# Gated linear attention: q and k from one product, four state updates in four column groups, four state products in four row groups, and a new order

## The chip, the cores and the metric

One core of one Trainium2 chip. The metric is the device time of one execution in microseconds (us). TensorE is called PE here, VectorE DVE, ScalarE ACT, GpSimd POOL; SP issues the loads.

## The reference

Four layers run one after the other on 2048 tokens of width 512. Only the first, a gated linear attention, is touched:

```python
def step(S, xs):
    q_t, k_t, v_t, g_t = xs
    S = jnp.exp(g_t)[:, :, None] * S + k_t[:, :, None] * v_t[:, None, :]
    o_t = jnp.einsum('bk,bkv->bv', q_t, S)
    return (S, o_t)
...
q = x @ Wq.T                       # 512 -> K = 32
k_sig = sigmoid(x @ Wk.T)          # 512 -> K = 32
q = silu(q) * SCALE
gf = log_sigmoid(-k_sig)           # the decay is exp(gf) = sigmoid(-k_sig)
o = _gla(q, k_sig, x, gf)          # the state S is 32 x 512
go = o @ Wog.T + x @ Wig.T
rms = o * rsqrt(mean(o * o) + EPS) * g_weight
return rms * go * sigmoid(go)
```

The input is layer-normed first, and the output is added to the residual and layer-normed for the next layer. After it come a 16-expert feed-forward with a shared expert, a linear attention, and a layer on 256 chosen tokens. All of it is in float32.

## The kernel before

The attention runs over four blocks (n = 0 to 3) of four tiles (i = 0 to 3) of 128 tokens. Within a tile the recurrence is turned into matrix products, with running products of the decay over sub-blocks of 32 tokens. Every engine has its own queue, in an order written out by hand, and the queues meet at semaphores. Eight PSUM banks of 128x512 are there: banks 0 to 3 gather `go` of the block's four tiles, banks 4 to 7 are a ring. `Ring` hands the ring's banks out in the order of the list `tasks`; a product may start when the bank's last user has drained it.

In each block PE does, in this order:

- q product and k product (L443): the 32 columns of Wq, and of Wk, are stored four times over in `w_qk`, so that each product gives a full 128-row tile with q (or k) in all four groups of 32 rows. Four matmuls each.
- `project_in` (L400) for the four tiles: x times Wig, into `go`.
- it waits for `features`, the DVE chain below; then AT (L455, L456), the scores inside each tile, and KST (L460), the turned keys.
- `turn_x` (L430): the transposes of the next block's input, which wait for `normalise_rows` (L518) on DVE.
- for each tile `update` (L406; the tile's key-value product U, 32 rows of a bank), `output` (L412 the inner part, L414 the part of the state, `qx` rows 96 to 127 times `state` rows 96 to 127), and, some steps later, `turn` (L422, transposes of o) and `project_out` (L392, o times Wog into `go`).

In the trace each float32 matmul is two passes: a group written x16 is eight matmuls.

DVE does in each block `features` (L525 to L569): the scan for the running products (L527), their reciprocal (L528), q times its sigmoid (L531), twelve tiny copies and products that make the tables `cq` and `ck` (L547 to L558), two scalings (L559, L560) and the four scaled operands `qd`, `kd`, `qx`, `kx` (L563). Then it normalises the next block, masks the scores (L603), copies KST (L609), and makes the four state steps:

```python
dve.scalar_tensor_tensor(state[96:128, (t + 1) % 2, :], state[96:128, t % 2, :],
                         ck[96:128, 4 * i:4 * i + 1], bank(("U", n, i))[96:128, :],
                         ALU.mult, ALU.add).then_inc(s["state_out"], 1)
```

Among the steps stand `row_stats` of a later block (L506, L508) and `post` for each tile (L577 scale, L580 gate, L583 multiply, L585 add, L586 and L587 statistics), and last the second layer norm of the block (L639), for which POOL makes the reciprocal root (L304, L306). POOL makes one for each tile's `post` too, `rr`, behind that of `row_stats`.

ACT does the sigmoids of k (L361), of its negative (L362, the decay) and of q (L363), copies the turned input (L352), copies o and squares it (L331, L332; `o_out`), copies the turned o (L339; `ot_out`) and takes the sigmoid of `go` (L347; `sg_out`). The tile `o` has two buffers, so `o_out` of tile t waits for `og_out` (L577) of tile t-2.

Behind the fourth block PE goes on with transposes for the router (L220) and the shared expert (L682, L694).

Of the kernel before, what the change touches and what calls it, by code (L numbers as in the profile page):

```python
# [15 lines left out]
P = 128  # L16
# [24 lines left out]
for _name, _w in (("ident", P), ("causal", P), ("before", P), ("ones", P), ("own", 16), ("cq", 16), ("ck", 16),  # L41
                  ("expert", NE), ("rank", NE), ("restart", NT * NE), ("decay", NT),
                  ("neghalf", NT), ("addmask", 3 * P), ("earlier", P), ("slot", SEL),
                  ("number", 2 * NT)):
    _AT[_name] = (_n, _n + _w)
    _n += _w
# [4 lines left out]
def constants():  # L51
# [23 lines left out]
    cq[g == 3, :, 0] = 1  # L75
    put("own", own)
    put("cq", cq)
    put("ck", ck)
    put("expert", np.broadcast_to(np.arange(NE), (P, NE)))
# [160 lines left out]
def gated_linear_attention(k):  # L240
# [3 lines left out]
    w_qk, w_og, w_ig, gw = put(KT, 2 * P), put(KT, D), put(KT, D), put(D)  # L244
# [3 lines left out]
    ksig, decay, qsig, starts, prod, inv, qs = (put(BW) for _ in range(7))  # L248
# [9 lines left out]
    cq, ck, own = c(k, "cq"), c(k, "ck"), c(k, "own")  # L258

    tasks = [("xT", 0, j) for j in range(KT)]  # L260
    for n in range(NB):
        tasks += [("q", n), ("k", n), ("AT", n), ("KST", n)]
        if n + 1 < NB:
            tasks += [("xT", n + 1, j) for j in range(KT)]
        tasks += [("U", n, 0), ("o", n, 0), ("U", n, 1), ("o", n, 1), ("oT", n, 0), ("U", n, 2), ("o", n, 2),
                  ("oT", n, 1), ("U", n, 3), ("o", n, 3), ("oT", n, 2), ("oT", n, 3)]
# [5 lines left out]
             features att_out kst_out state_out o_out square_out rr_out ot_out go_full go_empty sg_out sg_used  # L272
# [6 lines left out]
    with nc.Block() as block:  # L279
# [19 lines left out]
        def _(pool):  # L299
# [14 lines left out]
            for n in range(NB):  # L314
                if n + 2 < NB:
# [9 lines left out]
        def _(act):  # L325
            def o_out(n, i):
                t = n * BT + i
                if t >= 2:
                    act.wait_ge(s["og_out"], t - 1)
                ring.full(act, ("o", n, i))  # L330
                act.activation(o[:, i % 2, :], bank(("o", n, i)), ACT.Copy).then_inc(s["o_out"], 1)  # L331
# [25 lines left out]
            for n in range(NB):  # L357
                ring.full(act, ("k", n))
                if n:
                    act.wait_ge(s["features"], n)  # L360
                act_done(act, act.activation(ksig, bank(("k", n)), ACT.Sigmoid))  # L361
                act.activation(decay, ksig, ACT.Sigmoid, scale=-1.0).then_inc(s["decay_out"], 1)  # L362
                act.activation(qsig, bank(("q", n)), ACT.Sigmoid).then_inc(s["qsig_out"], 1)  # L363
# [19 lines left out]
        def _(pe):  # L383
# [19 lines left out]
            def update(n, i):  # L403

                ring.free(pe, ("U", n, i))
                pe.matmul(bank(("U", n, i))[96:128, :], kst[:, i, :], xn[n % 2][:, i, :],  # L406
                          start=True, stop=True).then_inc(ring.filled, 1)

            def output(n, i):
                t = n * BT + i  # L410
                ring.free(pe, ("o", n, i))
                pe.matmul(bank(("o", n, i)), att[:, i, :], xn[n % 2][:, i, :], start=True, stop=False)  # L412
                pe.wait_ge(s["state_out"], t + 1)
                pe.matmul(bank(("o", n, i)), qx[96:128, i * P:(i + 1) * P], state[96:128, t % 2, :],  # L414
                          start=False, stop=True).then_inc(ring.filled, 1)

            def turn(n, i):
# [3 lines left out]
                for j in range(KT):  # L421
                    mm = pe.transpose(bank(("oT", n, i))[:, j * P:(j + 1) * P], o[:, i % 2, j * P:(j + 1) * P], ident)  # L422
# [12 lines left out]
            for n in range(NB):  # L435
                if n == 0:
                    pe.wait_ge(s["w_qk_in"], 16)
                for h, what in enumerate("qk"):
                    ring.free(pe, (what, n))
                    for j in range(KT):  # L440
                        if h == 0:
                            pe.wait_ge(ring.empty(("xT", n, j)), ring.at[("xT", n, j)] // 4 + 1)
                        mm = pe.matmul(bank((what, n)), w_qk[:, j, h * P:(h + 1) * P], xnt[n % 2][:, j, :],  # L443
                                       start=(j == 0), stop=(j == KT - 1))
                    mm.then_inc(ring.filled, 1)
# [49 lines left out]
        def _(dve):  # L495
# [26 lines left out]
            def features(n):  # L522
# [4 lines left out]
                done(dve.tensor_tensor_scan(prod, decay, starts, 0.0, ALU.mult, ALU.add))  # L527
                dve.reciprocal(inv, prod)  # L528
                ring.full(dve, ("q", n))
                dve.wait_ge(s["qsig_out"], n + 1)  # L530
                ins = dve.scalar_tensor_tensor(qs, bank(("q", n)), float(DK) ** -0.5, qsig, ALU.mult, ALU.mult)  # L531
                ins.then_inc(ring.empty(("q", n)), 1)
                dve.sem_inc(ring.empty(("k", n)), 1)

# [6 lines left out]
                def q_(g, b):  # L541
                    return q3[g * SUB:(g + 1) * SUB, :, b]

# [3 lines left out]
                dve.tensor_copy(q_(0, 3), whole(0, 2))  # L547
                dve.tensor_copy(q_(3, 1), whole(3, 0))
# [5 lines left out]
                dve.tensor_tensor(q_(3, 2), q_(3, 1), whole(3, 1), ALU.mult)  # L554
                done(dve.tensor_tensor(k_(3, 2), k_(3, 3), whole(3, 2), ALU.mult))
                dve.tensor_tensor(q_(3, 3), q_(3, 2), whole(3, 2), ALU.mult)
                done(dve.tensor_tensor(k_(3, 1), k_(3, 2), whole(3, 1), ALU.mult))
                done(dve.tensor_tensor(k_(3, 0), k_(3, 1), whole(3, 0), ALU.mult))  # L558
                dve.tensor_tensor(qs, qs, prod, ALU.mult)  # L559
                done(dve.tensor_tensor(ksig, ksig, inv, ALU.mult))  # L560
# [6 lines left out]
                scaled(kd, ksig, own)  # L567
                scaled(qx, qs, cq)
                scaled(kx, ksig, ck).then_inc(s["features"], 1)  # L569

            def post(n, i):
# [5 lines left out]
                dve.scalar_tensor_tensor(og, o[:, i % 2, :], rr[:, i:i + 1], gw, ALU.mult,  # L577
# [16 lines left out]
            dve.memset(state[96:128, 0, :], 0.0).then_inc(s["state_out"], 1)  # L594
# [3 lines left out]
            for n in range(NB):  # L598
# [17 lines left out]
                def step(i):  # L616

                    t = n * BT + i
                    ring.full(dve, ("U", n, i))
                    dve.scalar_tensor_tensor(state[96:128, (t + 1) % 2, :], state[96:128, t % 2, :],  # L620
                                             ck[96:128, 4 * i:4 * i + 1], bank(("U", n, i))[96:128, :],
                                             ALU.mult, ALU.add).then_inc(s["state_out"], 1)
                    dve.wait_ge(s["state_out"], t + 2)
                    dve.sem_inc(ring.empty(("U", n, i)), 1)
# [1648 lines left out]
```

## Time and profile before

| | |
|---|---|
| median of 3 runs | 1225.67 us |
| lowest and highest | 1222.52 and 1226.68 us |
| span of the profiled execution | 1221.1 us |
| PE busy | 1118.1 us (92% of the span) |
| DVE busy | 488.3 us (40%) |
| ACT busy | 291.8 us (24%) |
| POOL busy | 221.5 us (18%) |
| the four attention blocks | 18.95 to 238.64 us of the span |

The span is 4.6 us below the median of the runs; that difference is taken to stay. A busy engine is one with an instruction in flight; matmuls overlap, so a group's busy time is a little longer than the time to the next group's start.

### The profile page before, as it was taken

The numbers are of one execution on the slowest core, as the hardware profiler recorded it, in microseconds if no ns is written. First come the engines' busy times: TensorE is split into PE (matmuls) and PEld (weight loads), VectorE is DVE, ScalarE is ACT, GpSimd is POOL, SyncE is SP. The second block draws the span as 40 slices with busy tenths as digits, with TensorE's granted clock in tenths as the row PEclk, the third lists the DMA queues.
The fourth block names the chain that finished last, engine by engine and source line by source line (L and its number), as shares of the span: only waits on it lengthen the run. The fifth ranks groups of instructions, "written<-read, shape, count | busy, mean of one in ns | idle before, by whom it ended". The sixth has DMA issues, their size and how long they took to land. (4 is left out here: it accounts for less than half of the span.)

```text
span 1221.1 us, 11019 instructions
## 1 busy us (share of the span) xinstructions
PE 1118.1 (92%) x3892; PEld 643.9 (53%) x3892; DVE 488.3 (40%) x962; ACT 291.8 (24%) x581; POOL 221.5 (18%) x234
## 2 busy tenths in 40 slices
PE   4999999999989999999999999999896429898998
PEld 2444444434437777777754455454342228774775
DVE  4575747525410000000006673602478746664100
ACT  2212131441002212222211111121672512343100
POOL 0101000100540000000023464431266310000000
PEclk9999999999999999999999999999899659999999
DMA  9600000030364665555533022000023454332340
GB/s 364 246 1 0 1 1 0 1 147 1 133 244 152 215 215 191 194 184 191 190 142 116 10 70 58 11 0 9 0 82 144 188 186 136 104 104 86 120 153 20
DMA packets 37293, 134.53 MB, mean 110 GB/s; under 512 B 4305, under 2 KB 4305, under 8 KB 34433
## 3 DMA queue, kind: packets, MB, share of 16 engines
q1 hardware_dynamic: 27088, 106.37, 24.5%
q0 software_dynamic: 5664, 18.35, 4.4%
q10 hardware_dynamic: 4496, 9.25, 1.9%
q8 instruction: 24, 0.39, 0.1%
q14 instruction: 21, 0.16, 0.0%
HBM read 95.95 MB, written 38.28 MB: 110 GB/s over the span
## 5 line engine op out<-in xcount | busy, mean ns | idle before, releaser
L1008 PE MATMUL ps<-arena 128*128 128x256 f32 (+1 forms) x768 | 170.6, 382 | 0.7 <-ACT arena L1044 0.7
L1008 PEld LDWEIGHTS ps<-arena 128*128 128x128 f32 (+1 forms) x768 | 140.4, 183 | 34.5 <-issue 7.2
L1078 DVE TENSOR_TENSOR arena<-ps,arena 128x256 f32<-128x256 f32 (+1 forms) x48 | 20.3, 423 | 246.0 <-ACT arena L1052 246.0
L1274 PE MATMUL ps<-xnt,arena 128*128 128x512 f32 x256 | 111.8, 592 | 0.0
L1969 PE MATMUL ps<-arena,xnt 128*128 128x256 f32 x448 | 102.7, 387 | 4.1 <-DVE arena L2126 2.8
L1969 PEld LDWEIGHTS ps<-arena,xnt 128*128 128x128 f32 x448 | 86.4, 194 | 20.3 <-issue 5.8
L1115 POOL DMA_INDIRECT arena<-expert_out,small x32 | 34.5, 1080 | 285.0 <-DMA expert_out<-arena 275.9
L1021 PE MATMUL ps<-arena 128*128 128x512 f32 (+1 forms) x192 | 85.1, 592 | 0.0
L682 PE MATMUL ps<-xnt,arena 128*128 128x512 f32 (+1 forms) x192 | 83.3, 593 | 0.0
L1274 PEld LDWEIGHTS ps<-xnt,arena 128*128 128x128 f32 x256 | 48.0, 190 | 57.4 <-issue 57.4
L1567 PE MATMUL ps<-arena 128*128 128x512 f32 x128 | 65.2, 654 | 13.6 <-DVE rows L1611 10.2
L392 PE MATMUL ps<-arena 128*128 128x512 f32 x128 | 59.0, 610 | 1.4 <-ACT arena L339 1.3
L1134 DVE SCALAR_TENSOR_TENSOR rows<-arena,small,rows 128x512 f32<-128x512 f32 x32 | 52.8, 1651 | 16.2 <-DMA arena<-expert_out,small 15.5
L682 PEld LDWEIGHTS ps<-xnt,arena 128*128 128x128 f32 (+1 forms) x192 | 34.6, 181 | 46.7 <-issue 46.6
L1267 PE MATMUL ps<-arena,xnt 128*128 128x512 f32 x128 | 55.6, 592 | 0.0
L400 PE MATMUL ps<-arena,xnt 128*128 128x512 f32 x128 | 55.6, 592 | 0.0
L1021 PEld LDWEIGHTS ps<-arena 128*128 128x128 f32 (+1 forms) x192 | 35.3, 190 | 38.5 <-issue 34.6
L1052 ACT ACTIVATE arena<-ps 128x256 f32<-128x256 f32 (+1 forms) x48 | 18.4, 383 | 147.1 <-PE ps L1008 147.1
L1567 PEld LDWEIGHTS ps<-arena 128*128 128x128 f32 x128 | 25.6, 208 | 51.4 <-issue 26.6
L823 POOL DMA_INDIRECT expert_in<-rows,small x32 | 31.4, 981 | 79.1 <-DVEq L873 69.6
L304 POOL TENSOR_SCALAR small<-small 128x1 f32<-128x1 f32 (+1 forms) x24 | 5.7, 239 | 219.4 <-ACT arena L332 88.2
L694 PE MATMUL ps<-arena 128*128 128x512 f32 (+1 forms) x96 | 41.9, 592 | 0.0
(296 smaller groups left out, 1486.8 us busy)
## 6 DMA issues: line engine op xcount, KB each, us to landing
arena<-in_w_expert_dram SPq DMA_DIRECT2D x16, 2176.0 KB, 9.2
xnt<-in_chunks_dram SPq DMA_DIRECT2D x48, 512.0 KB, 3.5
rows_kept<-rows SPq DMA_DIRECT2D x4, 2050.0 KB, 6.8
expert_in<-arena SPq DMA_DIRECT2D x1, 8192.0 KB, 34.8
arena<-expert_in SPq DMA_DIRECT2D x16, 512.0 KB, 10.4
expert_out<-arena ACTq DMA_DIRECT2D x16, 512.0 KB, 10.1
rows<-in_x_dram SPq DMA_DIRECT2D x4, 1024.0 KB, 16.2
out_dram<-arena SPq DMA_DIRECT2D x16, 256.0 KB, 2.0
```

Source lines behind the costliest of these rows:

```text
L392: mm = pe.matmul(ps[:, i, :], ot[:, i % 2, j, :], w_og[:, j, :], start=False, stop=(j == KT - 1))
L400: pe.matmul(ps[:, i, :], xnt[n % 2][:, j, i * P:(i + 1) * P], w_ig[:, j, :], start=(j == 0), stop=False)
L682: mm = pe.matmul(k.ps[0:FROWS[m], inner.bank((what, n, m)), :], up[:, j, lo:lo + FROWS[m]], k.x2nt[n][:, j, :], start=(j == 0), stop=(j == ...
L694: mm = pe.matmul(k.ps[:, outer.bank(("down", n, i)), :], k.h_shared[n % 2][0:FROWS[m], m, i * P:(i + 1) * P], down[0:FROWS[m], m, :], star ...
L1008: mm = pe.matmul(ps[0:FROWS[m], up_bank[m], h * CAP:(h + 1) * CAP], up[:, j, lo:lo + FROWS[m]], k.xet[:, j, :], start=(j == 0), stop=(j == ...
L1021: mm = pe.matmul(ps[:, down_bank[a], :], k.he[0:FROWS[m], m, a * P:(a + 1) * P], down[0:FROWS[m], m, :], start=(m == 0), stop=(m == FM - 1))
L1115: pool.indirect_dma_start(out=k.taken[q % 8], out_offset=None, in_=k.expert_out[:, :], in_offset=bass.IndirectOffsetOnAxis(ap=k.take[slot] ...
L1134: dve.scalar_tensor_tensor(x, k.taken[q % 8], k.weight[slot][:, t:t + 1], x, ALU.mult, ALU.add).then_inc(k.combined["taken_used"], 1)
L1267: mm = pe.matmul(bank(("Q", n, m)), w_q[:, j, m * P:(m + 1) * P], xnt[n % 2][:, j, :], start=(j == 0), stop=(j == KT - 1))
L1274: mm = pe.matmul(bank((what, n, i)), xnt[n % 2][:, j, i * P:(i + 1) * P], w[:, j, :], start=(j == 0), stop=(j == KT - 1))
L1567: mm = pe.matmul(bank(("out", n, i)), out_t[n % 2][:, m, i * P:(i + 1) * P], kvo[:, m, :], start=(m == 0), stop=(m == KT - 1))
L1969: mm = pe.matmul(bank((what, i))[:, hh * SEL:(hh + 1) * SEL], chunk(what, i)[:, j, hh * P:(hh + 1) * P], ht[:, j, :], start=(j == 0), stop ...
```

## The change

- The q and k products become one: `w_qk` is half as wide (Wq twice, Wk twice), rows 0 to 63 of the result hold q, rows 64 to 127 hold k. ACT takes the sigmoid of k twice, into both halves of `ksig`; DVE makes `qs` in two instructions, one for each half.
- `update` makes all four U products of a block at once, tile i into rows 32i to 32i+31 of one bank. The state lives in row group i for tile i; a DVE step reads group i and writes group i+1. `outputs` makes the four inner products, then the four state products, tile i from row group i of `qst` and `state`.
- `qst` (q scaled by the product of the decays from the block's tile start) and `tile_decay` need prefix products in a table `pre`: POOL makes them (`prefixes`), and POOL also makes `kd` in DVE's place. DVE's tiny instructions drop from twelve to nine. `qx` is made on 96 rows.
- The reciprocal moves behind the tiny instructions, and q's part behind the reciprocal and `k_scaled`.
- `project_in` of tile 3 moves from before the wait for `features` to behind the outputs. `turn` 0 and 1 stand behind it, and then `project_out` 0 to 3 with `turn` 2 and 3 between them.
- `o` has four buffers. All four state steps stand together on DVE, then `row_stats`, then the four `post`.
- `starts`, `prod`, `inv`, `qst` lie in a part of `xnt` that is not used at that time.

```diff
-    w_qk, w_og, w_ig, gw = put(KT, 2 * P), put(KT, D), put(KT, D), put(D)
+    w_qk, w_og, w_ig, gw = put(KT, P), put(KT, D), put(KT, D), put(D)
...
-    o, ot, sg = put(2, D), put(2, KT, P), put(2, D)
+    o, ot, sg = put(BT, D), put(2, KT, P), put(2, D)
+    tile_decay = put(BT)
...
-        tasks += [("q", n), ("k", n), ("AT", n), ("KST", n)]
+        tasks += [("qk", n), ("AT", n), ("KST", n)]
         if n + 1 < NB:
             tasks += [("xT", n + 1, j) for j in range(KT)]
-        tasks += [("U", n, 0), ("o", n, 0), ("U", n, 1), ("o", n, 1), ("oT", n, 0), ("U", n, 2), ("o", n, 2),
-                  ("oT", n, 1), ("U", n, 3), ("o", n, 3), ("oT", n, 2), ("oT", n, 3)]
+        tasks += [("U", n)] + [("o", n, i) for i in range(BT)] + [("oT", n, i) for i in range(BT)]
...
+            def prefixes(n):
+                pool.wait_ge(s["products"], n + 1)
+                if n:
+                    pool.wait_ge(s["qst_out"], n)
+                    pool.wait_ge(s["state_out"], n * BT + 1)
+                end = prod.rearrange("p (c b t) -> p c b t", b=4, t=SUB)[:, :, :, SUB - 1]
+                pre3 = pre.rearrange("p (c b) -> p c b", b=4)
+                pool_done(pool, pool.tensor_copy(pre3[:, :, 1], end[:, :, 0]))
+                pool_done(pool, pool.tensor_tensor(pre3[:, :, 2], pre3[:, :, 1], end[:, :, 1], ALU.mult))
+                pool_done(pool, pool.tensor_tensor(pre3[:, :, 3], pre3[:, :, 2], end[:, :, 2], ALU.mult))
+                pool.tensor_tensor(tile_decay, pre3[:, :, 3], end[:, :, 3], ALU.mult).then_inc(s["prefixes"], 1)
+                pool.wait_ge(s["k_scaled"], n + 1)
+                pool.tensor_tensor(kd.rearrange("p (c t) -> p c t", t=SUB),
+                                   ksig.rearrange("p (c t) -> p c t", t=SUB), wide(own, SUB),
+                                   ALU.mult).then_inc(s["kd_out"], 1)
...
+                act.activation(ksig[k_rows, :], b[k_rows, :], ACT.Sigmoid)
+                act_done(act, act.activation(ksig[q_rows, :], b[k_rows, :], ACT.Sigmoid))
                 act.activation(decay, ksig, ACT.Sigmoid, scale=-1.0).then_inc(s["decay_out"], 1)
-                act.activation(qsig, bank(("q", n)), ACT.Sigmoid).then_inc(s["qsig_out"], 1)
+                act.activation(qsig[q_rows, :], b[q_rows, :], ACT.Sigmoid).then_inc(s["qsig_out"], 1)
                 if n + 1 < NB:
                     xt_out(n + 1)
                 o_out(n, 0)
                 o_out(n, 1)
+                o_out(n, 2)
                 ot_out(n, 0)
-                o_out(n, 2)
+                o_out(n, 3)
                 ot_out(n, 1)
                 sg_out(n, 0)
-                o_out(n, 3)
                 ot_out(n, 2)
...
+            def update(n):
+                ring.free(pe, ("U", n))
+                for i in range(BT):
+                    mm = pe.matmul(bank(("U", n))[i * DK:(i + 1) * DK, :], kst[:, i, :], xn[n % 2][:, i, :],
+                                   start=True, stop=True)
+                mm.then_inc(ring.filled, 1)
+            def outputs(n):
+                for i in range(BT):
+                    ring.free(pe, ("o", n, i))
+                    pe.matmul(bank(("o", n, i)), att[:, i, :], xn[n % 2][:, i, :], start=True, stop=False)
+                pe.wait_ge(s["qst_out"], n + 1)
+                for i in range(BT):
+                    g = slice(i * DK, (i + 1) * DK)
+                    pe.wait_ge(s["state_out"], n * BT + i + 1)
+                    pe.matmul(bank(("o", n, i)), qst[g, i * P:(i + 1) * P], state[g, n % 2, :],
+                              start=False, stop=True).then_inc(ring.filled, 1)
...
-                for i in range(BT):
+                for i in range(BT - 1):
                     project_in(n, i)
+                pe.wait_ge(s["kd_out"], n + 1)
                 pe.wait_ge(s["features"], n + 1)
...
-                update(n, 0)
-                output(n, 0)
-                update(n, 1)
-                output(n, 1)
+                update(n)
+                outputs(n)
+                project_in(n, 3)
                 turn(n, 0)
-                update(n, 2)
-                output(n, 2)
                 turn(n, 1)
                 project_out(n, 0)
-                update(n, 3)
-                output(n, 3)
                 turn(n, 2)
                 project_out(n, 1)
                 turn(n, 3)
...
+                done(dve.reciprocal(inv, prod))
+                dve.tensor_tensor(ksig, ksig, inv, ALU.mult).then_inc(s["k_scaled"], 1)
+                ring.full(dve, ("qk", n))
+                dve.wait_ge(s["qsig_out"], n + 1)
+                b = bank(("qk", n))
+                for rows_ in (q_rows, k_rows):
+                    ins = dve.scalar_tensor_tensor(qs[rows_, :], b[q_rows, :], float(DK) ** -0.5, qsig[q_rows, :],
+                                                   ALU.mult, ALU.mult)
+                done(ins)
+                dve.sem_inc(ring.empty(("qk", n)), 1)
+                done(dve.tensor_tensor(qs, qs, prod, ALU.mult))
...
                 scaled(qd, qs, own)
-                scaled(kd, ksig, own)
-                scaled(qx, qs, cq)
-                scaled(kx, ksig, ck).then_inc(s["features"], 1)
+                scaled(kx, ksig, ck)
+                scaled(qx[0:96, :], qs[0:96, :], cq[0:96, :]).then_inc(s["features"], 1)
+                dve.wait_ge(s["prefixes"], n + 1)
+                scaled(qst, qs, pre).then_inc(s["qst_out"], 1)
...
-                step(0)
-                step(1)
-                step(2)
+                ring.full(dve, ("U", n))
+                for i in range(BT):
+                    step(i)
+                dve.sem_inc(ring.empty(("U", n)), 1)
                 if n + 2 < NB:
                     row_stats(n + 2)
-                post(n, 0)
-                step(3)
-                post(n, 1)
-                post(n, 2)
-                post(n, 3)
+                for i in range(BT):
+                    post(n, i)
```

## Rows read from the trace of the kernel before

**Rows 1.** Each engine's busy us in five stretches, then granted clock, DMA share, GB/s.

```profile
18.95:75.21 56.26, 53.40 (x158) 23.48 (x157) 33.30 (x66) 14.25 (x29) 5.92 (x12) 1.00 0.56 218
75.21:133.16 57.95, 55.09 (x157) 24.04 (x156) 36.22 (x70) 12.94 (x27) 5.93 (x12) 0.97 0.00 1
133.16:186.38 53.22, 53.17 (x157) 23.56 (x156) 33.06 (x62) 13.05 (x27) 4.14 (x10) 1.00 0.00 0
186.38:238.64 52.26, 51.35 (x142) 21.78 (x140) 31.22 (x58) 10.98 (x23) 4.15 (x10) 1.00 0.00 0
238.64:360.09 121.45, 116.20 (x334) 51.25 (x332) 45.65 (x98) 25.24 (x40) 32.60 (x34) 1.00 0.29 111
```

**Rows 2.** PE's instructions in order, block 1: start us, us, line, forms, passes.

```profile
82.08 13.90 PE L400 MATMUL ps<-arena,xnt 128*128 128x512 f32 x32
95.81 0.38 PE L455 MATMUL ps<-arena 128*128 128x128 f32 x2
...
98.05 1.97 PE L430 MATMUL ps<-con,arena 128*128 128x128 f32 x16
99.94 1.05 PE L406 MATMUL ps<-arena 128*32 128x512 f32 x2
100.92 1.12 PE L412 MATMUL ps<-arena 128*128 128x512 f32 x2
101.98 1.12 PE L414 MATMUL ps<-arena 32*128 32x512 f32 x2
```

**Rows 3.** The same, block 2: `project_out` of tile 1.

```profile
175.33 3.60 PE L392 MATMUL ps<-arena 128*128 128x512 f32 x8
```

**Rows 4.** ACT's instructions in order, block 1.

```profile
82.28 0.60 ACT L361 ACTIVATE arena<-ps 128x512 f32<-128x512 f32 x1 [6.27 <-PE ps L443]
82.91 0.63 ACT L362 ACTIVATE arena<-arena 128x512 f32<-128x512 f32 x1
...
103.19 0.60 ACT L331 ACTIVATE arena<-ps 128x512 f32<-128x512 f32 x1 [2.39 <-PE ps L414]
...
104.17 0.20 ACT L332 ACTIVATION_READ_ACCUMULATOR arena<-ps 128x1 f32 x1
```

**Rows 5.** DVE's instructions in order, from block 0's tail through block 1.

```profile
76.39 0.68 DVE L580 TENSOR_TENSOR arena<-ps,arena 128x512 f32<-128x512 f32 x1
...
80.99 1.92 DVE L639 TENSOR_SCALAR rows<-rows,small 128x512 f32<-128x512 f32 x4 [1.41 <-POOL small L306]
83.57 0.18 DVE L525 COPY arena<-arena 128x16 f32<-128x16 f32 x1 [0.66 <-ACT arena L362]
...
85.20 3.35 DVE L528 RECIPROCAL arena<-arena 128x512 f32<-128x512 f32 x1
88.47 0.63 DVE L531 SCALAR_TENSOR_TENSOR arena<-ps,arena 128x512 f32<-128x512 f32 x1
...
90.90 0.69 DVE L559 TENSOR_TENSOR arena<-arena 128x512 f32<-128x512 f32 x1
...
92.22 2.50 DVE L563 TENSOR_TENSOR arena<-arena,con 128x512 f32<-128x512 f32 x4
94.64 1.91 DVE L518 TENSOR_SCALAR arena<-rows,small 128x512 f32<-128x512 f32 x4
...
107.78 0.76 DVE L620 SCALAR_TENSOR_TENSOR arena<-arena,con,ps 32x512 f32<-32x512 f32 x1 [2.91 <-PE ps L406]
108.76 2.88 DVE L506 BATCH_NORM_STATS2 small<-rows 128x6 f32<-128x512 f32 x4 [0.22 <-DVE arena L620]
```

**Rows 6.** Groups by line and shape: POOL's 128x512 product (busy us, mean ns).

```profile
L1210 POOL TENSOR_TENSOR arena<-arena 128x512 f32<-128x512 f32 x16 | 20.3, 1266 | 65.7 <-ACT arena L1234 65.7
```

**Rows 7.** PE from the start of a short idle: us, busy, granted clock.

```profile
64.70:76.70 12.00, 9.14 (x25) 1.00 0.00 0
121.00:133.00 12.00, 9.16 (x20) 0.86 0.00 1
```

**Rows 8.** The same, from the start of a long idle.

```profile
355.10:367.90 12.80, 7.16 (x23) 0.73 0.87 336
858.50:870.50 12.00, 7.60 (x10) 0.72 0.00 0
919.20:931.20 12.00, 7.49 (x26) 0.86 0.49 197
1124.00:1137.00 13.00, 8.30 (x30) 0.74 0.13 40
```

More of the change, by code:

```diff
@@ L40 @@
 _n = 0
-for _name, _w in (("ident", P), ("causal", P), ("before", P), ("ones", P), ("own", 16), ("cq", 16), ("ck", 16),
+for _name, _w in (("ident", P), ("causal", P), ("before", P), ("ones", P), ("own", 16), ("cq", 16), ("ck", 16), ("pre", 16),
                   ("expert", NE), ("rank", NE), ("restart", NT * NE), ("decay", NT),
@@ L78, in constants @@
     put("ck", ck)
+    first = np.zeros((P, BT, 4))
+    first[:, :, 0] = 1
+    put("pre", first)
     put("expert", np.broadcast_to(np.arange(NE), (P, NE)))
@@ L247, in gated_linear_attention @@
     xnt = [put_x(KT, BW) for _ in range(2)]
-    ksig, decay, qsig, starts, prod, inv, qs = (put(BW) for _ in range(7))
+    put_x.at = 3 * KT * BW
+    starts, prod, inv, qst = (put_x(BW) for _ in range(4))
+    ksig, decay, qsig, qs = (put(BW) for _ in range(4))
     qd, kd, qx, kx = (put(BW) for _ in range(4))
     att, kst, state = put(BT, P), put(BT, DK), put(2, D)
-    o, ot, sg = put(2, D), put(2, KT, P), put(2, D)
+    o, ot, sg = put(BT, D), put(2, KT, P), put(2, D)
+    tile_decay = put(BT)
     og, gated, junk = put(D), put(D), put(D)
@@ L271, in gated_linear_attention @@
     s = sems(k, "gla", """w_qk_in w_og_in w_ig_in gw_in ln_stats ln_rstd ln_out xnt_out decay_out qsig_out
-             features att_out kst_out state_out o_out square_out rr_out ot_out go_full go_empty sg_out sg_used
+             products prefixes k_scaled kd_out features qst_out att_out kst_out state_out o_out square_out rr_out ot_out go_full go_empty sg_out sg_used
              og_out ln2_stats ln2_rstd ln2_out zero_out zeros_in""")
@@ L327, in o_out @@
                 t = n * BT + i
-                if t >= 2:
-                    act.wait_ge(s["og_out"], t - 1)
+                if n:
+                    act.wait_ge(s["og_out"], t - BT + 1)
                 ring.full(act, ("o", n, i))
-                act.activation(o[:, i % 2, :], bank(("o", n, i)), ACT.Copy).then_inc(s["o_out"], 1)
+                act.activation(o[:, i, :], bank(("o", n, i)), ACT.Copy).then_inc(s["o_out"], 1)
                 act.activation(junk, bank(("o", n, i)), ACT.Square,
@@ L437, in _ @@
                     pe.wait_ge(s["w_qk_in"], 16)
[L438 to L445, printed above, removed]
+                ring.free(pe, ("qk", n))
+                for j in range(KT):
+                    pe.wait_ge(ring.empty(("xT", n, j)), ring.at[("xT", n, j)] // 4 + 1)
+                    mm = pe.matmul(bank(("qk", n)), w_qk[:, j, :], xnt[n % 2][:, j, :],
+                                   start=(j == 0), stop=(j == KT - 1))
+                mm.then_inc(ring.filled, 1)
                 if n == 0:
                     pe.wait_ge(s["w_ig_in"], 16)
-                for i in range(BT):
+                for i in range(BT - 1):
                     project_in(n, i)
+                pe.wait_ge(s["kd_out"], n + 1)
                 pe.wait_ge(s["features"], n + 1)
@@ L526, in features @@
                 done(dve.memset(first, 0.0))
[L527 to L533, printed above, removed]
+                dve.tensor_tensor_scan(prod, decay, starts, 0.0, ALU.mult, ALU.add).then_inc(s["products"], 1)
+                dve.wait_ge(s["products"], n + 1)
                 end = prod.rearrange("p (c b t) -> p c b t", b=4, t=SUB)[:, :, :, SUB - 1]
@@ L593, in _ @@
             dve.memset(starts, 0.0)
-            dve.memset(state[96:128, 0, :], 0.0).then_inc(s["state_out"], 1)
+            dve.memset(state[0:DK, 0, :], 0.0).then_inc(s["state_out"], 1)
             normalise_rows(0)
@@ L618, in step @@
                     t = n * BT + i
-                    ring.full(dve, ("U", n, i))
-                    dve.scalar_tensor_tensor(state[96:128, (t + 1) % 2, :], state[96:128, t % 2, :],
-                                             ck[96:128, 4 * i:4 * i + 1], bank(("U", n, i))[96:128, :],
+                    here, there = (slice(g * DK, (g + 1) * DK) for g in (i, (i + 1) % BT))
+                    dve.scalar_tensor_tensor(state[there, (t + 1) // BT % 2, :], state[here, n % 2, :],
+                                             tile_decay[here, i:i + 1], bank(("U", n))[here, :],
                                              ALU.mult, ALU.add).then_inc(s["state_out"], 1)
                     dve.wait_ge(s["state_out"], t + 2)
-                    dve.sem_inc(ring.empty(("U", n, i)), 1)
-                step(0)
-                step(1)
-                step(2)
+                ring.full(dve, ("U", n))
+                for i in range(BT):
+                    step(i)
+                dve.sem_inc(ring.empty(("U", n)), 1)
                 if n + 2 < NB:
                     row_stats(n + 2)
-                post(n, 0)
-                step(3)
-                post(n, 1)
-                post(n, 2)
-                post(n, 3)
+                for i in range(BT):
+                    post(n, i)
                 dve.wait_ge(s["ln2_rstd"], n + 1)
```

38 lines of the change are left out of this document (11 added, 27 removed).

## The prediction

> **What bounds the kernel now.** I read the busy shares by stage first, then PE's and DVE's instructions in order. In the four blocks PE is busy for 51.35 to 55.09 us of 52.26 to 57.95 us [rows 1]; blocks 0 and 1 hold 2.86 us of idle each, where `turn` 3 and `project_out` 2 wait for `o_out` behind POOL's late `rr`, and block 1 also a stretch at half clock. DVE is busy for 31 to 36 us, ACT for 11 to 14, and no block moves much data. PE is the bound, and behind the blocks it stays busy for 116.20 of 121.45 us [rows 1], with the router's chain hung between its own steps. So time that leaves the blocks leaves the kernel, provided that PE still starts each block's products at once. That is what the reader is to watch in DVE: a block begins on PE at 75.21, but DVE ends the block before only at 82.91 (80.99 + 1.92) and hands over its last operand at 94.72 (92.22 + 2.50) [rows 5], 1.1 us before PE asks at 95.81 [rows 2]. The chain beside PE is nearly as long as PE's own cover.
>
> **The parts, step by step.** Let Q be PE's start of a block and G its start of AT.
>
> *One q and k product.* A pass of 512 columns takes 13.73 / 32 = 0.43 us (82.08 to 95.81) [rows 2]. Two products are 16 passes, 6.87 us (75.21 to 82.08); one is 3.43. Off PE: 3.43 us a block, before any wait.
>
> *The wait for `features`.* Before G PE now has the product and three `project_in`: 3.43 + 3 x 3.43 = 13.7 us. DVE's chain S to the end was 94.72 - 83.57 = 11.15 us [rows 5]. Now: start to reciprocal 1.63 (85.20 - 83.57); nine tiny instructions at the pace of the twelve (from 88.47 + 0.55 to 90.90 is 1.88, so 0.16 each), 1.5; reciprocal 3.4; k scaled 0.6; q in two halves, 0.55 + 0.63 + 0.15 for the wait on a PSUM reader, 1.3; q scaled 0.7; three operands at 0.605 to 0.69, 1.9. Sum 11.1: what goes to POOL is paid back by the second half of q. The halved partition count saves nothing, I take it, since the state step on 32 rows takes 0.76 us, as much as a full tile's [rows 5].
>
> S starts at the later of two. The decay: ACT began 0.20 us after PE's next group [rows 2, 4], 0.50 more for the second sigmoid, then 0.63 and 0.66, so Q + 3.43 + 1.99 = Q + 5.4. DVE's own tail: the last gate (L580) began at Q + 1.18 and the tail ended at Q + 7.7 [rows 5]. Its place hardly moves, since it follows the last `project_out` through ACT: each tile's `post` takes 3.9 us of DVE and `project_out` with a `turn` 3.9 of PE. Before, a decay at Q + 8.3 hid it. So S is Q + 5.4 in block 0, which has no tail ahead, and Q + 7.75 in blocks 1 to 3; G is S + 11.1, Q + 16.55 and Q + 18.85. PE stands idle for 2.8 us in block 0 and for 5.1 us in each other. This wait takes the place of the product saved.
>
> *POOL.* `kd` is one 128x512 product, 1.27 us [rows 6]. It begins at S + 7.2 and is asked for at S + 11.1, so it costs nothing; it would cost from 3.9 us on. Its four small ones have from S + 1.6 to S + 7.2; a pair of them on 128x4 cost DVE 1.41 us of waiting ahead of L639 [rows 5], so four take some 2.8 us and are hidden too. DVE still makes `qst`, 0.6 us, ahead of `normalise_rows` (94.64 + 1.91 was 1.8 us behind `features` [rows 5]): `turn_x` can start at G + 2.55 where PE is there at G + 2.24 (98.05 - 95.81 [rows 2]). 0.3 us.
>
> *Updates and state products.* `turn_x` is 1.89 us, so U starts at G + 4.44 (block 3, without it, at G + 3.17). Before, an update takes 0.98, an inner product 1.06, a state product 1.05: two passes and 0.12 to 0.20 for the change of shape [rows 2]; 12.3 us a block. Kept together, each kind pays that once. What the groups of four give no row shows. Bounds: nothing overlaps, 3.55 us for the U products and 3.64 for the state products; or all four run at once, 0.98 and 1.05. I take the case between. The two passes of one product need the same strip and can't run together, and PE takes its queue in order, so pass two of tile i can only run beside pass one of tile i+1: eight passes in five slots, 2.27 and 2.35 us.
>
> *The steps on DVE.* A step is 0.98 us (108.76 - 107.78 [rows 5]). The four stand behind the last U, and the inner product of tile 3 needs U's bank, drained after the fourth. U ends at G + 6.71, the bank is free at G + 10.8; PE has had its three inner products since G + 9.3 and waits 1.5 us. Tile 3: 0.86 + 0.2, G + 11.85; state products to G + 14.05; `project_in` 3 to G + 17.5; `turn` 0 to G + 18.1. ACT's copy and square take 1.3 us a tile (103.19 to 104.37, and 0.1 [rows 4]); three are done by G + 16.7, covered by `project_in` 3. The turned tile is copied by G + 18.85, when `project_out` 0 starts: 3.43 + 0.49, then 186.38 - 175.33 = 11.05 for the rest [rows 1, 3], 14.97. The next block starts at G + 33.8. The four buffers of o and the posts at the end remove the 2.86 us waits: `rr` is there by about G + 16.5, asked for at G + 23.
>
> *Sum.* Block 0: 16.55 + 33.8 = 50.4. Blocks 1 and 2: 52.7 each. Block 3: 51.4. In all 207.1 against 238.64 - 18.95 = 219.7, which is 12.6 us less.
>
> *The clock.* Behind an idle PE the granted clock tends to 0.5 (1.2 of 2.4 GHz) for some us. Long idles, 3.5 to 5 us, are four: in all the clock fell. Their means over 12 to 13 us are 0.72 to 0.86 [rows 8], that is (1 - mean) x 2 x length = 3.4, 6.7, 6.8 and 6.9 us at half, and half of it lost: 3.0 us on average. Idles of 2.2 to 2.9 us are four: two had no dip, two one of 3.4 us (0.86 of 12 us) [rows 7]; 0.85 us on average. So blocks 1 to 3 lose 3.0, less the 0.3 wait that it covers, 2.65 each, and block 0 0.85: 8.8 us. Net gain 12.6 - 8.8 = 3.8 us, 1217.3 us of span, and 1221.9 by the median. The clock bounds: dips from 3.4 to 6.9 us, cost 4.2 to 11.2, gain 8.4 to 1.4.
>
> *Weighed by a page.* The inner order of passes is what I chose without a row. The Trainium skill's "TensorE: Matmul & The Clock Gate", part 3 (Packing small matmuls), says two things: four row tiles of 512 columns measured 3.07 times as fast, and matmuls start and end strictly in queue order. No run here shows either yet. By the first alone, as an estimate, four products take 3.44 / 3.07 = 1.1 us, close to the full overlap below; by the second the case between follows, since each product here is two passes.
>
> **Rivals.**
> 1. *Full overlap.* The strips take both passes of all four products at once: U 0.98, state 1.05 us. U ends at G + 5.4, the bank frees at G + 9.55, state products end at G + 11.65, `project_out` 0 at G + 16.5; period from G 31.5. Blocks sum to 197.7, 22.0 less, with the clock 13.2 less: 1212.5. For it: nothing in the rows forbids it. Against: none shows two matmuls in the array at once.
> 2. *No overlap* (slower). U 3.55, state 3.64 us. The bank is free at G + 12.05, state products end at G + 16.7, `project_out` 0 at G + 21.35; period from G 36.3. Sum 217.0, 2.7 less, with the clock 6.1 more: 1231.8. Grouping then only delays: the DVE steps no longer run under PE's products. It decides the sign alone: with the clock's 8.8 us, the overlap must save over 1.5 us a block, of 2.6 in the case between. For it: passes stand one behind the other at 0.43 us everywhere. The same happens if the change does not do what it says.
> 3. *The clock stays up* at a 5 us idle: every case 8.0 us better. Against it all four rows [rows 8]. I give it little, inside the others.
>
> **How the numbers follow.** Overlap between 0.4, full 0.25, none 0.35. The likeliest gives 1221.9, its own range 1217 to 1225. The whole range reaches from full overlap (1212.5, a little less with short dips) to none (1231.8): 1209 to 1232. A measurement tells 0.3%, 3.7 us, from no change. Faster: all of full, and a little over half of the case between, 0.47. Slower: none with all but the shortest dips, 0.25. The rest, 0.28.
>
> **What would show it.** PE idle of about 5 us before AT in blocks 1 to 3, released by DVE's `features`, and about 2.8 in block 0. Half clock behind it. The spacing between U passes: 0.43, or starts in pairs, or all in under 1 us. A wait of 1.5 us ahead of the fourth inner product, on DVE's steps. `turn` without the old wait on `o_out`. Wrong would make it: passes that overlap otherwise; a DVE tail that ends earlier or a chain that is shorter than 11.1 us on half tiles; POOL slowing DVE where they share time; and waits behind 360 us that move with the blocks' end.

## The result and the profile after

| | before | after |
|---|---|---|
| median of 4 runs | 1224.95 us | 1208.61 us |
| lowest to highest | 1222.52 to 1226.68 us | 1205.58 to 1213.85 us |
| span of the profiled execution | 1221.1 us | 1209.1 us |

The ratio is 0.9861, with a 95% interval from 0.9832 to 0.9891: 1.4% faster, 16.3 us by the medians. Forecast were 3.8 us.

First the stages. Each engine's busy time in the four blocks, in the router and shared expert behind them, and in the rest; then granted clock, DMA share, GB/s:

```profile
18.98:70.30 51.32, 47.48 (x150) 23.76 (x150) 33.40 (x64) 15.22 (x29) 7.76 (x17) 0.93 0.60 234
70.30:121.05 50.75, 44.94 (x149) 22.57 (x148) 36.51 (x68) 13.62 (x28) 7.78 (x17) 0.97 0.00 0
121.05:171.78 50.73, 44.93 (x150) 22.44 (x149) 33.37 (x60) 13.62 (x28) 6.10 (x15) 0.97 0.00 1
171.78:223.91 52.13, 46.14 (x133) 21.93 (x132) 31.56 (x56) 11.55 (x24) 6.10 (x15) 0.87 0.00 1
223.91:345.35 121.44, 116.20 (x334) 51.27 (x332) 45.66 (x98) 25.23 (x40) 32.58 (x34) 1.00 0.29 111
345.35:1209.10 863.75, 788.59 (x2936) 498.96 (x2936) 300.94 (x597) 212.06 (x432) 167.55 (x150) 0.95 0.34 118
```
The blocks begin at 18.98 and end at 223.91: 51.32, 50.75, 50.73 and 52.13 us, 204.9 in all, where they were 56.26, 57.95, 53.22 and 52.26, 219.7 in all [rows 1]. That is 14.8 us less. PE was busy for 51 to 55 us of each; now it is for 45 to 47.5, and its granted clock is 0.93, 0.97, 0.97 and 0.87 where it was 1.00, 0.97, 1.00 and 1.00: lower in all but the second. The next stage takes 121.44 us as before, so the blocks' gain is carried whole to 345.35 (360.09 before).

Behind that the profiled execution gives 2.7 us back: 863.75 us where it was 861.01. One place holds it, an idle with a half-clock stretch behind it. First the kernel before, then the changed one, at the same q product of the last layer (start us, us, passes, idle before it and its releaser):

```profile
1060.84 3.71 PE L1969 MATMUL ps<-arena,xnt 128*128 128x256 f32 x16 [2.76 <-DVE arena L2126]
```
```profile
1045.65 6.69 PE L1989 MATMUL ps<-arena,xnt 128*128 128x256 f32 x16 [2.76 <-DVE arena L2146]
```
The same 16 passes behind the same 2.76 us of idle took 3.71 us at full clock and 6.69 at half. This belongs to the execution and not to the change. The experiments below leave this part of the kernel alone, and behind the same idle the same product took 3.71 us in the first, second, third and sixth, 5.11 in the seventh, 6.74 in the fourth and 6.68 in the eighth. The four runs of the changed kernel lie 8.3 us apart.

PE in block 1, in order of time:

```profile
73.73 10.46 PE L426 MATMUL ps<-arena,xnt 128*128 128x512 f32 x24
89.25 0.76 PE L485 MATMUL ps<-arena 128*128 128x128 f32 x2 [5.06 <-issue]
...
93.16 1.97 PE L461 MATMUL ps<-con,arena 128*128 128x128 f32 x16
95.06 1.06 PE L433 MATMUL ps<-arena 128*32 128x512 f32 x8
96.05 2.84 PE L440 MATMUL ps<-arena 128*128 128x512 f32 x6
99.39 1.12 PE L440 MATMUL ps<-arena 128*128 128x512 f32 x2 [0.49 <-DVEq L651]
100.44 1.14 PE L445 MATMUL ps<-arena,xnt 32*128 32x512 f32 x8
101.51 3.70 PE L426 MATMUL ps<-arena,xnt 128*128 128x512 f32 x8
105.05 1.04 PE L453 MATMUL ps<-con,arena 128*128 128x128 f32 x8
106.34 3.70 PE L418 MATMUL ps<-arena 128*128 128x512 f32 x8 [0.25 <-ACT arena L362]
```
Against the kernel before [rows 2]: the third `project_in` ends near 84.0, and AT waits 5.06 us. The four U products start at 95.06 and end at 96.05, 0.99 us for eight passes. The three inner products follow without a gap, the fourth waits 0.49 us. The four state products take 1.07 us (100.44 to 101.51). The idle ahead of `project_out` 0 is 0.25 us.

How the U passes lie shows in narrow slices of their time: us, busy, and how many of them are in flight:

```profile
95.06:95.16 0.10, 0.10 (x4) 1.00 0.00 0
...
95.46:95.56 0.10, 0.10 (x8) 1.00 0.00 0
...
95.86:95.96 0.10, 0.10 (x4) 1.00 0.00 0
```
Four passes are in flight at the start and four at the end, with eight counted in the slices between: the first passes of all four products run side by side, then their second passes. (The overlap of 0.16 us between the two is the modelled end of a pass, here as everywhere.)

DVE from the last gate of block 0 to the steps of block 1:

```profile
71.46 0.68 DVE L603 TENSOR_TENSOR arena<-ps,arena 128x512 f32<-128x512 f32 x1
...
76.06 1.92 DVE L659 TENSOR_SCALAR rows<-rows,small 128x512 f32<-128x512 f32 x4 [1.41 <-POOL small L311]
77.89 0.18 DVE L550 COPY xnt<-arena 128x16 f32<-128x16 f32 x1
...
81.02 3.35 DVE L572 RECIPROCAL xnt<-xnt 128x512 f32<-128x512 f32 x1
...
85.02 1.37 DVE L578 SCALAR_TENSOR_TENSOR arena<-ps,arena 64x512 f32<-64x512 f32 x2
...
87.26 1.89 DVE L585 TENSOR_TENSOR arena<-arena,con 128x512 f32<-128x512 f32 x3
...
96.19 3.08 DVE L643 SCALAR_TENSOR_TENSOR arena<-arena,ps 32x512 f32<-32x512 f32 x4 [2.16 <-PE ps L433]
99.50 2.88 DVE L531 BATCH_NORM_STATS2 small<-rows 128x6 f32<-128x512 f32 x4 [0.22 <-DVE arena L643]
```
These answer to the DVE rows of before [rows 5]. The last gate starts at Q + 1.16 (71.46 - 70.30), the tail ends at 77.98, Q + 7.7, and `features` begins at once, at 77.89, where it used to wait 0.66 us for the decay. The chain ends at 89.15. The four steps take 3.08 us and the next instruction starts 3.31 us after the first of them. POOL's part:

```profile
79.55 0.19 POOL L321 COPY con<-xnt 128x4 f32<-128x4 f32 x1 [3.52 <-DVE xnt L552]
...
80.39 0.20 POOL L324 TENSOR_TENSOR arena<-con,xnt 128x4 f32<-128x4 f32 x1
85.18 1.05 POOL L326 TENSOR_TENSOR arena<-arena,con 128x512 f32<-128x512 f32 x1 [4.58 <-DVE arena L573]
```
The four small ones are done at 80.59, and `kd` takes 1.05 us and ends at 86.23, 2.9 us before the chain does.

### The profile page after: what moved, and what is told of

Its sections match the earlier page's. It is cut to its first block and busy times, and to the rows that moved or that the text cites. A ratio compares the mean times of both kernels' runs of the same rounds, so it can differ in the third digit from the quotient of the medians.

```text
span 1209.1 us, 10964 instructions
## 1 busy us (share of the span) xinstructions
PE 1091.7 (90%) x3860; PEld 644.4 (53%) x3860; DVE 488.3 (40%) x954; ACT 294.4 (24%) x585; POOL 229.3 (19%) x254
## 5 line engine op out<-in xcount | busy, mean ns | idle before, releaser
L1989 PE MATMUL ps<-arena,xnt 128*128 128x256 f32 x448 | 106.0, 396 | 4.4 <-DVE arena L2146 2.8
L1989 PEld LDWEIGHTS ps<-arena,xnt 128*128 128x128 f32 x448 | 88.8, 200 | 21.4 <-issue 5.8
L426 PEld LDWEIGHTS ps<-arena,xnt 128*128 128x128 f32 x128 | 24.0, 190 | 31.7 <-issue 31.7
## 6 DMA issues: line engine op xcount, KB each, us to landing
arena<-expert_in SPq DMA_DIRECT2D x16, 512.0 KB, 10.4
expert_out<-arena ACTq DMA_DIRECT2D x16, 512.0 KB, 10.2
```

The source lines that it names most:

```text
L426: pe.matmul(ps[:, i, :], xnt[n % 2][:, j, i * P:(i + 1) * P], w_ig[:, j, :], start=(j == 0), stop=False)
L1989: mm = pe.matmul(bank((what, i))[:, hh * SEL:(hh + 1) * SEL], chunk(what, i)[:, j, hh * P:(hh + 1) * P], ht[:, j, :], start=(j == 0), stop ...
```

## The experiments

Each is an edit of the changed kernel, but for the fifth. Every time stands against its own runs of the kernel before: a median of 1224.68 us for the first four and 1224.03 us for the others.

**1. U products in one strip.**

```diff
-    mm = pe.matmul(bank(("U", n))[i * DK:(i + 1) * DK, :], kst[:, i, :], ...
+    mm = pe.matmul(bank(("U", n))[0:DK, :], kst[:, i, :], ...
...
-    tile_decay[here, i:i + 1], bank(("U", n))[here, :],
+    tile_decay[here, i:i + 1], bank(("U", n))[0:DK, :],
```

> The changed kernel, but all four U products of a block go to rows 0 to 31 of the bank, so that they share one strip of columns; the state steps read those rows, and the state is not the reference's. Same instructions, same sizes. Theory (all eight passes of four strips run at once, 0.99 us for the group in the profile of the changed kernel): the group now takes 3.5 us, the bank is free 2.5 us later, each block is 2.5 us longer, 10 us over four blocks, near 1219 us. Rival (passes overlap in pairs only, or the trace shows overlap that is not there and the time came from elsewhere): 5 us longer, or no change.

Measured: 1217.44 us, ratio 0.9940 (0.9919 to 0.9960), 8.8 us above the changed kernel. The U group and the start of the inner products on PE:

```profile
96.58 3.65 PE L433 MATMUL ps<-arena 128*32 128x512 f32 x8
100.16 2.84 PE L440 MATMUL ps<-arena 128*128 128x512 f32 x6
```
Eight passes now take 3.58 us to the next group (96.58 to 100.16), one behind the other. The four different strips are what made them 0.99 us, and this is worth 2.6 us a block in the order of time, 10.4 in all, where the medians show 8.8; the runs of the two kernels spread over 3.6 and 8.3 us.

**2. State products from one row group.**

```diff
-    pe.matmul(bank(("o", n, i)), qst[g, i * P:(i + 1) * P], state[g, n % 2, :],
+    pe.matmul(bank(("o", n, i)), qst[0:DK, i * P:(i + 1) * P], state[0:DK, n % 2, :],
```

> The changed kernel, but all four state products of a block read row group 0 of qst and of the state, so that they share one strip of rows; the result is not the reference's. Theory (the four run at once, 1.07 us for the group): the group takes 3.6 us, each block 2.5 us longer, 10 us in all, near 1219 us. Rival (pairs): 5 us; rival (hidden behind ACT's copies of o): under 2 us.

Measured: 1218.89 us, ratio 0.9947 (0.9928 to 0.9965), 10.3 us above the changed kernel.

```profile
99.82 1.06 PE L433 MATMUL ps<-arena 128*32 128x512 f32 x8
...
105.20 3.70 PE L445 MATMUL ps<-arena,xnt 32*128 32x512 f32 x8
108.83 3.70 PE L426 MATMUL ps<-arena,xnt 128*128 128x512 f32 x8
```
```profile
106.42 0.60 ACT L354 ACTIVATE arena<-ps 128x512 f32<-128x512 f32 x1 [5.90 <-PE ps L445]
```
The U group is as in the changed kernel (1.00 us), the state group takes 3.63 us (105.20 to 108.83) where it took 1.07. 2.56 us a block are 10.2 us, as much as the medians show. ACT's copy of the first o starts 1.22 us behind the group's first pass, and the group runs on for 2.4 us behind that. So the first product has both its passes ahead of the last ones here, and isn't spread over the whole group.

**3. Useless work in the idle.**

```diff
+    def filler(n):
+        if n:
+            pe.wait_ge(s["go_empty"], n * BT)
+        for j in range(KT):
+            pe.matmul(ps[:, 3, :], xnt[n % 2][:, j, 0:P], w_ig[:, j, :],
+                      start=(j == 0), stop=(j == KT - 1))
...
     for i in range(BT - 1):
         project_in(n, i)
+    filler(n)
     pe.wait_ge(s["kd_out"], n + 1)
```

> The changed kernel with four useless matmuls, 3.43 us of TensorE, ahead of the wait for features in each block; they write tile 3's go bank before project_in of that tile starts it anew. Theory (the 5 us idle before AT is there whatever TensorE does, and costs more by the clock that falls behind it): the added 13.7 us cost nothing, idle falls to 1.6 us, the half-speed stretches of the four blocks go, and the kernel gets 5 to 10 us faster, near 1201 us. Rival (TensorE bounds the blocks): 13.7 us slower, 1222 us. Rival (the idle absorbs it but the clock is no cost): unchanged.

Measured: 1199.39 us, ratio 0.9787 (0.9769 to 0.9804), 9.2 us below the changed kernel, with 13.7 us more of PE's work in it. Its four runs lie within 0.4 us of each other. The four blocks:

```profile
18.66:66.05 47.39, 46.56 (x159) 22.56 (x158) 33.49 (x64) 15.09 (x30) 7.76 (x17) 1.00 0.65 256
66.05:115.29 49.24, 46.86 (x158) 22.50 (x156) 36.44 (x68) 13.62 (x28) 7.78 (x17) 1.00 0.00 1
115.29:164.53 49.24, 46.87 (x158) 22.49 (x157) 33.28 (x60) 13.62 (x28) 6.09 (x15) 1.00 0.00 0
164.53:212.74 48.21, 44.96 (x141) 20.70 (x140) 31.55 (x56) 11.55 (x24) 6.10 (x15) 1.00 0.00 1
```
And the filler (L433 here) and AT behind it in block 1:

```profile
79.78 3.60 PE L433 MATMUL ps<-arena,xnt 128*128 128x512 f32 x8
85.01 0.46 PE L493 MATMUL ps<-arena 128*128 128x128 f32 x2 [1.63 <-issue]
```
The blocks are 47.39, 49.24, 49.24 and 48.21 us, 194.1 in all, and the clock is 1.00 in each. The idle before AT is 1.63 us. So the work ahead of AT did not bound the blocks. (The two product groups behind AT do count in full, by experiments 1 and 2.) The blocks are 204.9 - 194.1 = 10.8 us shorter, by 3.9, 1.5, 1.5 and 3.9 us, and the kernel 9.2 us by the medians. About 0.7 us of the 10.8 isn't behind an idle of the blocks: the first product of block 0 took 4.40 us in the changed kernel's execution (18.98 to 23.38) and 3.43 here, and AT started at Q + 17.9 and Q + 17.2. The other 10 us are what the clock behind the four idles cost.

**4. The second norm later.**

```diff
     features(n)
     if n + 1 < NB:
         normalise_rows(n + 1)
...
     dve.sem_inc(ring.empty(("KST", n)), 1)
+    if n:
+        second_norm(n - 1)
...
-    dve.wait_ge(s["ln2_rstd"], n + 1)
-    for i in range(BT):
-        ...
-    ins.then_inc(s["ln2_out"], 1)
+    if n == NB - 1:
+        second_norm(n)
```

> The changed kernel with the second layer norm of a block (the last VectorE work of the block) moved behind the next block's KST copy, where VectorE waits for U. Theory (that tail sets the start of features in blocks 1 to 3, and with it the idle before AT): features start some 1.9 us earlier, as soon as the decay is there, idle falls from 5.1 to 3.2 us in three blocks, 5.5 us less in all, and up to 3 us more where the clock stays up: 1200 to 1203 us. Rival (the idle is set by another chain): no change.

Measured: 1201.04 us (1196.94 to 1202.73), ratio 0.9789 (0.9763 to 0.9815), 7.6 us below the changed kernel. AT in block 1 on PE, then the start of `features` and the moved norm on DVE:

```profile
84.72 0.77 PE L485 MATMUL ps<-arena 128*128 128x128 f32 x2 [3.00 <-issue]
```
```profile
73.36 0.18 DVE L550 COPY xnt<-arena 128x16 f32<-128x16 f32 x1 [1.17 <-ACT arena L388]
...
89.79 1.91 DVE L625 TENSOR_SCALAR rows<-rows,small 128x512 f32<-128x512 f32 x4
```
The block starts at 67.83; `features` starts at Q + 5.5, behind the decay now, where it was Q + 7.6. The idle before AT is 3.00 us for 5.06, in blocks 2 and 3 too. The norm stands at 89.79, where DVE waited for U, and costs nothing. DVE's tail set the idle of blocks 1 to 3, as forecast. Behind what is left of the idle the clock still falls: the two passes of AT above took 0.77 us, where the third experiment has 0.46.

**5. The kernel before with four buffers of o, and nothing else.**

```diff
-    o, ot, sg = put(2, D), put(2, KT, P), put(2, D)
+    o, ot, sg = put(BT, D), put(2, KT, P), put(2, D)
...
-    if t >= 2:
-        act.wait_ge(s["og_out"], t - 1)
+    if n:
+        act.wait_ge(s["og_out"], t - BT + 1)
```

> The kernel before with four buffers of o instead of two and nothing else of the change (starts, prod and inv move to free room). Theory: the 2.86 us waits of blocks 0 and 1 go, 5.7 us, and with them the half-clock stretch behind one of them, 1.7 us: 1217 to 1219 us. Rival: the wait only moves to the late rr of POOL and to the gate on VectorE, no change.

Measured: 1214.80 us, ratio 0.9927 (0.9902 to 0.9952), 9.2 us below the kernel before. The end of block 0 and the start of block 1:

```profile
65.52 0.60 PE L424 MATMUL ps<-con,arena 128*128 128x128 f32 x4
65.96 7.03 PE L394 MATMUL ps<-arena 128*128 128x512 f32 x16
72.83 7.03 PE L445 MATMUL ps<-xnt,arena 128*128 128x512 f32 x16
```
`turn` 3 and `project_out` 2 and 3 stand without an idle. The blocks run from 19.43 to 230.58, 211.2 us for 219.7. More than half of the change's gain is to be had by this part alone, 8.5 us of 14.8 in the blocks: the waits, and the clock behind one of them. That is more than was expected, 7.4 us and 1217 to 1219. The one product and the packed groups add the other 6.3 us of the blocks (211.2 to 204.9), 6.2 by the medians.

**6. U products in two strips.**

```diff
-    mm = pe.matmul(bank(("U", n))[i * DK:(i + 1) * DK, :], kst[:, i, :], ...
+    h = i % 2 * DK
+    mm = pe.matmul(bank(("U", n))[h:h + DK, :], kst[:, i, :], ...
```

> The changed kernel with the four U products in two strips of columns by turns, 0, 1, 0, 1; the state is not the reference's. Theory (passes in different strips run at once, and only the same strip makes them wait, whatever stands between): two rounds of 0.86 us, a group of 1.85 us. Rival (overlap is only to be had with all four strips used): 3.5 us. The group's length is read, not the kernel's time; by it the kernel is 1.7 to 3.5 us longer than the changed one.

Measured, in a single run: 1209.89 us, which is too little to read the kernel's time from, and the group

```profile
94.87 1.91 PE L434 MATMUL ps<-arena 128*32 128x512 f32 x8
96.71 2.84 PE L441 MATMUL ps<-arena 128*128 128x512 f32 x6
```
takes 1.84 us to the next (94.87 to 96.71): two rounds of two products. Overlap goes strip by strip, by two as by four.

**7. Real work in the idle.** The second norm as in the fourth, and

```diff
-    for i in range(BT - 1):
+    for i in range(BT):
         project_in(n, i)
...
     outputs(n)
-    project_in(n, 3)
     turn(n, 0)
...
     o_out(n, 1)
-    o_out(n, 2)
     ot_out(n, 0)
+    o_out(n, 2)
     o_out(n, 3)
```

> The changed kernel with the second norm moved as in the fourth experiment, project_in of tile 3 put back ahead of the wait for features, where it is real work in the idle, and ACT turning to the first oT ahead of the third o. Theory: TensorE has 17.2 us ahead of AT, VectorE hands over at about 17.0, no idle and no clock loss there; after the state products TensorE waits 1.4 us for the first o and about 1.3 us in pieces, 3.4 us where project_in, turns and wait took 4.7. Per block about 0.9 us less than with the second norm alone, plus the clock: 1193 to 1197 us. Rival (what leaves one idle comes back in the other, and the clock falls there): no gain over 1201 us.

Measured: 1194.02 us (1189.31 to 1195.90), ratio 0.9748 (0.9713 to 0.9783), 30 us below the kernel before and the fastest of all.

```profile
69.75 13.90 PE L426 MATMUL ps<-arena,xnt 128*128 128x512 f32 x32
...
95.59 0.63 PE L453 MATMUL ps<-con,arena 128*128 128x128 f32 x4 [1.45 <-ACTq L358]
96.95 1.09 PE L453 MATMUL ps<-con,arena 128*128 128x128 f32 x4 [0.73 <-ACTq L358]
97.83 4.72 PE L418 MATMUL ps<-arena 128*128 128x512 f32 x8
```
`project_in` runs on into AT without an idle. The wait moved behind the state products, 1.45 and 0.73 us, and the clock falls behind it in blocks 1 to 3, not in block 0: `project_out` 0 took 4.72 us here and 3.70 at full clock. The runs are 6.6 us apart; no trace of the others tells why.

**8. `project_in` 3 back, and nothing else.**

```diff
-    for i in range(BT - 1):
+    for i in range(BT):
         project_in(n, i)
...
     outputs(n)
-    project_in(n, 3)
```

> The changed kernel with project_in of tile 3 back ahead of the wait for features, as it stood before the change. Theory: the move is worth nothing in TensorE's order of time (3.43 us of work leave an idle of 3.43 us behind the outputs, where ACT's three copies of o hold up the first oT), but the idle before AT falls to 1.6 us and the new one comes in pieces under 1.5 us, so the clock stays up: 5 to 9 us faster than the changed kernel, 1200 to 1204 us. Rival (project_in is what hides ACT's copies of o, and its move is worth what it covers): 10 us or more slower than that, 1212 us or above.

Measured: 1207.33 us (1203.27 to 1207.77), ratio 0.9849 (0.9820 to 0.9878), 1.3 us below the changed kernel and within its spread. Block 1 ahead of AT, then behind the state products:

```profile
89.07 0.46 PE L485 MATMUL ps<-arena 128*128 128x128 f32 x2 [1.64 <-issue]
```
```profile
101.32 0.63 PE L453 MATMUL ps<-con,arena 128*128 128x128 f32 x4 [1.44 <-ACTq L358]
102.68 1.07 PE L453 MATMUL ps<-con,arena 128*128 128x128 f32 x4 [0.73 <-ACTq L358]
104.62 6.12 PE L418 MATMUL ps<-arena 128*128 128x512 f32 x8 [0.88 <-ACT arena L362]
```
Half of this was right: 3.43 us of work left the one idle (now 1.64) and came back as another (1.44 + 0.73 + 0.88), so the move is worth nothing in PE's order of time: from the start of the state products to `project_out` 0 it is 5.9 us in both. The expectation that the clock stays up was wrong, and with it the 1200 to 1204 us. In block 1 it fell ahead of the third idle: the four passes of `turn` 1 already took 1.07 us for 0.63, and `project_out` 0 took 6.12 for 3.70. It fell in blocks 0 and 3 as well, behind a third idle of 1.26 and 1.31 us, but not in block 2, which has 1.44, 0.73 and 1.31.

## Why the prediction came out as it did

**What bounds.** Right for the kernel before, where taking out PE's waits alone gave 8.5 us of the blocks (fifth experiment). In the changed kernel PE's work bounds the blocks only behind AT, as the third experiment shows; the prediction had this in its idle. The gain was carried whole through the next stage. "Time that leaves the blocks leaves the kernel" held: 14.8 us of the blocks, 14.7 at 360.09.

**The wait for `features`.** Right to a few tenths. Forecast were 2.8 us of idle in block 0 and 5.1 in the others, measured 3.00 and 5.06; S at Q + 7.75, measured Q + 7.6; a chain of 11.1 us, measured 11.26 (77.89 to 89.15). AT of block 0 started at Q + 17.9 for Q + 16.55, most of it by the first product's 4.40 us, which the forecast had at 3.43. The halves of q did cost a full instruction each (1.37 us for two). That DVE's tail sets S is shown by the fourth experiment, that PE's work ahead of AT sets nothing by the third.

**POOL.** Right, and cheaper than the bounds: 1.05 us for `kd`, about 1.04 for the four small ones.

**Updates and state products.** This is the step that failed: "eight passes in five slots, 2.27 and 2.35 us". The groups take 0.99 and 1.07 us, the values that stand under the first rival. The first passes of all four products run together, then the second ones. I had taken the passes to stand in the queue product by product and the queue to be strict. The second experiment bears out the first half: with one strip for all, the first product is whole long before the group's end, or ACT couldn't copy its o while the group runs on. The changed kernel differs from it only in the rows that are read, and there the first passes of products 2 to 4 start ahead of the second pass of product 1. So it is the strict start that failed; this is inferred, since the trace doesn't show the queue itself. Experiments 1, 2 and 6 show that only sharing a strip makes them wait. Of the two statements of the Trainium skill's "TensorE: Matmul & The Clock Gate" (part 3) that were weighed, the measured one, 3.07 times for four row tiles, was the better guide: here it is 3.63 / 1.07 = 3.4 times for the rows and 3.58 / 0.99 = 3.6 for the columns. From strict order, as I applied it to two passes, the pairs followed, and with four strips the runs show none. The sizes are 1.28 us for each group, and by the forecast's own sums 9.4 us over the blocks (207.1 against 197.7), 2.35 us each.

**The steps on DVE.** A second term was mis-sized: a step at 0.98 us. Standing together, four take 3.08 us, 0.77 each, and only the last shows the 0.22 us of waiting, ahead of `row_stats`. The 0.98 had been read at a step with `row_stats` behind it, too [rows 5]. The bank is free 4.33 us after the first U pass (99.39 - 95.06) where full overlap with 0.98 a step had 5.1, about 3 us over four blocks. The fourth inner product waits 0.49 us, not 1.5.

**The clock.** That the clock falls behind the four idles was right, and the total came near, about 10 us in the profiled execution and 9.2 by the medians (third experiment) for 8.8. The nearness is luck, since the parts don't fit. Forecast were 0.85 us in block 0 and 2.65 in each other; measured are 3.2, 1.5, 1.5 and 3.9. Worked out from the means as in [rows 8], the half-clock stretch is 6.9 us long behind the 3.00 us idle of block 0 (0.57 over 37 to 45 us), 3.4 us each behind the 5.06 us of blocks 1 and 2 (0.57 over 4 us), and 13.7 us in block 3 (0.51 over 188 to 202), behind 5.08 and 0.66 us. The length of the idle doesn't order them. With full overlap (197.7) less the 3 us of the steps the blocks should be 194.6 without it; the third experiment has 194.1.

**The buffers of o.** Right: the 2.86 us waits are gone, and the fifth experiment puts 8.5 us of the blocks on this part, where the two waits and the dip behind one of them had been counted as 7.4.

**The sum.** 12.6 + 9.4 + 3.1 - 10.8 = 14.3 us against 14.8 in the blocks. The other 1.5 us of the medians' 16.3 lie within the runs' spread. The chances leaned on the case between at 0.4 with no row for it; full overlap had 0.25, and with the shorter steps the measured 1208.61 lies just outside the range. The range was also cut short of its own terms: full overlap with the shortest dips gains 22.0 - 4.2 = 17.8 us, which is 1207.9, where it stopped at 1209.

## What to carry to other kernels

Small float32 products that keep to different strips of the array, by rows or by columns, run at once: put four with 32 rows or 32 columns next to each other in the queue and give each its own strip. Here the four in column strips shared a bank, and the four in row groups had one each; no run tries the row groups in one bank. When work leaves the bounding engine, ask when the engine beside it hands over: here the product saved became idle, DVE's tail set it, and moving 1.9 us of DVE's work, three times, to where it waited anyway gave 7.6 us. And price an idle of PE with its clock; useless matmuls in a 5 us idle made this kernel 9 us faster.

## What the runs showed of the hardware

- Matmuls of two passes overlap across strips pass by pass: eight passes in 0.99 us in four column strips, 1.84 in two, 3.58 in one; 1.07 us in four row groups and 3.63 in one.
- Dependent DVE steps on 32 rows that stand back to back follow each other at 0.77 us; `row_stats` starts 0.98 us behind the start of a step in both kernels.
- The clock fell behind idles of only 1.44 and 0.73 us with four transpose passes between them, in three of four blocks of the seventh experiment and in block 1 of the eighth, where `project_out` 0 took 6.12 us for eight passes where it takes 3.70 at full clock. Before the result I had counted only single idles of over 2 us.
